# Attention: the maxima's turns half a batch later, the last weighted sums in the next batch, and the masks of the maxima added by VectorE

### What is the reference?

```python
def attention_core(q, k, v, mask):                       # per batch and head, 256 x 256 scores
    scores = q @ k.T / sqrt(8) + mask
    return softmax(scores) @ v
# l1a: rotated q and k; a row sees itself and the 128 keys before it
# l1x, l3x: k and v from the context; masks from inputs
# l2a: causal; logw = -log1p(decay[h] * log1p(dist)) is added to the scores
# l3a: causal
x = x + attention_core(layernorm(x) @ Wq, ...) @ Wo
```

### Which lines change?

- The transposes of the maxima move: the first half from head 8 to head 12 of the body, the second from head 0 to head 2 of the next; ACT's copies move from heads 9 and 1 to 13 and 3. Both now use the bank `pa`.
- The last quarter of a batch's weighted sums moves from the end of its body to head 1 of the next, and what follows it (output transposes, projection, residual) moves two heads later.
- Layer norm, transposes and projections of batch n + 3 move one to three heads earlier.
- In l1a and l3a the mask matmuls of `scores_q` go, and DVE adds the mask in the operation that takes the maximum.
- In l2a, DVE multiplies heads 3, 8 and 13 by the factor table; POOL keeps 13 heads.
- SyncE sends the first two of the three bf16 parts of q and k earlier in its list in sublayers without rotation.

```diff
@@ -134,7 +134,6 @@
         self.KC = 384 if self.causal else 512
-        self.by_matmul = self.causal and not self.alibi
@@ -202,7 +201,7 @@
         pb = ps("pb", [P, 512])
-        mTp = [bank[:, 0:S].bitcast(BF16) for bank in (pb, pa)]
+        mTp = pa[:, 0:S].bitcast(BF16)
         ut = up[:, :, :].rearrange("p (t a) (h c) -> p t (a h) c", t=TPB, c=HP)
@@ -221,7 +220,16 @@
         exp_done = count("exp_done", H)
-        weighed = count("weighed", H)
+        DVE_HEADS = (3, 8, 13)
+        POOL_HEADS = [h for h in range(H) if h not in DVE_HEADS]
+        weighed = [count("weighed_p", len(POOL_HEADS)), count("weighed_d", len(DVE_HEADS))]
+
+        def weigh(e, done, n, h):
+
+            e.wait_ge(exp_done.sem, exp_done.at(n, h + 1))
+            e.tensor_tensor(prob[:, h % 8, 0:S], prob[:, h % 8, 0:S], alw[:, h, :], ALU.mult)
+            e.tensor_tensor(prob[:, h % 8, S:384], prob[:, h % 8, S:384], alw[:, h, 0:P], ALU.mult).then_inc(done.sem, 1)
+
         av_done = count("av_done", 4)
@@ -277,8 +285,9 @@
-            def parts_to_dram(n, i):
-                for a, done in enumerate((hi_done, mid_done, lo_done)):
+            def parts_to_dram(n, i, levels=(0, 1, 2)):
+                for a in levels:
+                    done = (hi_done, mid_done, lo_done)[a]
                     sp.wait_ge(done.sem, done.at(n))
@@ -335,10 +344,13 @@
                     stacks(n + 1, (n + 1) % 2, (n + 1) // B, 1)
+                early = (0, 1) if has(n + 2) and not of(n + 2).rope else ()
+                if early:
+                    parts_to_dram(n + 2, n % 2, early)
                 if has(n):
...
                 if has(n + 2):
-                    parts_to_dram(n + 2, n % 2)
+                    parts_to_dram(n + 2, n % 2, range(len(early), 3))
                     stacks(n + 2, n % 2, (n + 2) // B, 0)
@@ -361,7 +373,7 @@
         def _(pool):
-            start(pool, [rstd_done, turned, qk_done, lo_done, va_done, *bo_done, weighed, *mask_done])
+            start(pool, [rstd_done, turned, qk_done, lo_done, va_done, *bo_done, weighed[0], *mask_done])
             for l in layers:
@@ -415,12 +427,6 @@
                     pool.tensor_copy(va[i][:, :, :, 0:DH], vt[:, :, :, :]).then_inc(va_done.sem, 1)
-
-            def weigh(n, h):
-
-                pool.wait_ge(exp_done.sem, exp_done.at(n, h + 1))
-                pool.tensor_tensor(prob[:, h % 8, 0:S], prob[:, h % 8, 0:S], alw[:, h, :], ALU.mult)
-                pool.tensor_tensor(prob[:, h % 8, S:384], prob[:, h % 8, S:384], alw[:, h, 0:P], ALU.mult).then_inc(weighed.sem, 1)
@@ -453,9 +459,9 @@
                 for h in range(H):
-                    if has(n) and of(n).alibi:
-                        weigh(n, h)
-                    if h == 6 and has(n + 3):
+                    if has(n) and of(n).alibi and h in POOL_HEADS:
+                        weigh(pool, weighed[0], n, h)
+                    if h == 4 and has(n + 3):
                         rstds(n + 3)
@@ -470,7 +476,7 @@
         def _(dve):
-            start(dve, [ln_step, rest_done, max_done, mparts_done, on_step, x_done])
+            start(dve, [ln_step, rest_done, max_done, mparts_done, on_step, x_done, weighed[1]])
             for l in layers:
@@ -516,14 +522,12 @@
                 dve.wait_ge(s1_done.sem, s1_done.at(n, h + 1))
-                if l.by_matmul:
-                    for t, (c0, c) in enumerate(l.spans()):
-                        m = dve.tensor_reduce(negm[:, t, h:h + 1], s1[h % 2][:, c0:c0 + c], AX.X, ALU.max)
-                elif l.masked:
+                if l.masked:
...
                     for t, (c0, c) in enumerate(l.spans()):
-                        add = mb[0][i][:, t, :] if l.full_mask is not None else al[:, h, S - c:S]
+                        add = (mb[0][i][:, t, :] if l.full_mask is not None else al[:, h, S - c:S] if l.alibi else
+                               g.band_q[:, S - c:S] if l.window else g.tri_q[:, S - c:S])
                         m = dve.tensor_tensor_reduce(out=shown[h % 2 * 2 + t][:, 0:c], in0=s1[h % 2][:, c0:c0 + c], in1=add, scale=1.0,
@@ -574,21 +578,23 @@
                             maxima_parts(n + 1, of(n + 1), h // HH)
-                    if h == 1 and has(n - 1):
+                    if has(n) and of(n).alibi and h in DVE_HEADS:
+                        weigh(dve, weighed[1], n, h)
+                    if h == 3 and has(n - 1):
                         outputs(n - 1)
-                    if h == 6 and has(n - 1):
+                    if h == 8 and has(n - 1):
                         residual(n - 1, (n - 1) // B)
...
                             low(n + 2, n % 2)
-                        if h == 2 and of(n + 2).rope:
+                        if h == 1 and of(n + 2).rope:
                             rest(n + 2, n % 2)
                     if has(n + 3):
+                        if h == 4:
+                            statistics(n + 3)
                         if h == 6:
-                            statistics(n + 3)
-                        if h == 8:
                             normalised(n + 3)
-                        if h == 14 and not of(n + 3).rope:
+                        if h == 13 and not of(n + 3).rope:
                             rest(n + 3, (n + 3) % 2)
@@ -650,7 +656,7 @@
                 act.wait_ge(mT_psum.sem, mT_psum.at(n, j + 1))
-                act.activation(mT[i][j][:, :], mTp[j][0:2 * HH, 0:S], ACT.Copy).then_inc(mT_done.sem, 1)
+                act.activation(mT[i][j][:, :], mTp[0:2 * HH, 0:S], ACT.Copy).then_inc(mT_done.sem, 1)
@@ -674,8 +680,6 @@
             def body(n):
-                if has(n - 1):
-                    sums(n - 1, 1)
                 for h in range(H):
@@ -683,30 +687,32 @@
                         act.activation(prob[:, h % 8, 0:of(n).KC], s2[h % 2][:, 0:of(n).KC], ACT.Exp).then_inc(exp_done.sem, 1)
-                        if h == 1:
+                        if h == 3:
                             maxima_out(n, n % 2, 1)
-                        if h == 11:
+                        if h == 10:
                             sums(n, 0)
-                    if h == 4 and has(n - 1):
+                    if h == 2 and has(n - 1):
+                        sums(n - 1, 1)
+                    if h == 6 and has(n - 1):
                         outputs(n - 1)
-                    if h == 9 and has(n + 1):
+                    if h == 13 and has(n + 1):
                         maxima_out(n + 1, (n + 1) % 2, 0)
                     if has(n + 2) and n + 2 >= 2 and of(n + 2).rope:
-                        if h == 1:
+                        if h == 0:
                             high(n + 2, n % 2, of(n + 2))
...
                     if has(n + 3):
-                        if h == 10:
+                        if h == 9:
                             transposed(n + 3)
-                        if h == 12:
+                        if h == 11:
                             projected(n + 3, (n + 3) // B)
-                        if h == (14 if of(n + 3).rope else 12):
+                        if h == (13 if of(n + 3).rope else 11):
                             projected_v(n + 3)
                         if not of(n + 3).rope:
-                            if h == 13:
+                            if h == 12:
                                 high(n + 3, (n + 3) % 2, of(n + 3))
-                            if h == 15:
+                            if h == 14:
                                 middle(n + 3, (n + 3) % 2)
@@ -726,7 +732,6 @@
                 pe.wait_ge(onT_done.sem, onT_done.at(n - 4))
-                pe.wait_ge(mT_done.sem, mT_done.at(n - 2, 1))
@@ -769,24 +774,19 @@
                     l = layers[s]
-                    m = pe.matmul(out, stack[i][:, 0, h, t * P:(t + 1) * P], stack[i][:, 1, h, 0:c], start=True, stop=not l.by_matmul)
-                    if l.window:
-                        m = add(out, g.ident_bf[:, :], g.band_q[:, S - c:S])
-                    elif l.by_matmul:
-                        m = add(out[:, c - P:c], g.ident_bf[:, :], g.tri_q[:, P:S])
+                    m = pe.matmul(out, stack[i][:, 0, h, t * P:(t + 1) * P], stack[i][:, 1, h, 0:c], start=True, stop=True)
                 m.then_inc(s1_done.sem, 1)
...
                 if j == 0:
-                    pe.wait_ge(v_done.sem, v_done.at(min(n + 1, N - 1)))
-                    pe.wait_ge(onT_done.sem, onT_done.at(n - 2))
-                else:
                     pe.wait_ge(raw_done.sem, raw_done.at(min(n + 2, N - 1)))
                     pe.wait_ge(x_done.sem, x_done.at(n - 2))
+                else:
+                    pe.wait_ge(mT_done.sem, mT_done.at(n, 1))
                 for t in range(TPB):
-                    m = pe.transpose(mTp[j][0:2 * HH, t * P:(t + 1) * P], mparts[:, j, t, :, :].rearrange("p a h -> p (a h)"), g.ident_bf[:, :])
+                    m = pe.transpose(mTp[0:2 * HH, t * P:(t + 1) * P], mparts[:, j, t, :, :].rearrange("p a h -> p (a h)"), g.ident_bf[:, :])
```

(40 more changed lines are left out.)

### Where does the old version spend its time?

The page is one execution under the profiler, slowest core; times in us unless marked ns, Lnnn a source line. Parts: engine busy times, 40 slices in busy tenths (PEclk is TensorE's granted clock), DMA queues, the critical chain, the costliest instruction groups (busy, mean ns, idle before and its releaser), DMA issues. The chain is left out here.

```text
span 2661.3 us, 50083 instructions
## 1 busy us (share of the span) xinstructions
PE 2178.3 (82%) x17039; PEld 1529.2 (57%) x17039; DVE 1578.3 (59%) x5464; ACT 1220.2 (46%) x3014; POOL 679.9 (26%) x834
## 2 busy tenths in 40 slices
PE   5858664788885997776899999999977688888898
PEld 3536543576553664554566666666655466655565
DVE  3436633556775444663777777776755566665444
ACT  3424321455666222443566666666633355555222
POOL 2121355332112001787322222232210111231000
PEclk8668877899996998898899999999988899999899
DMA  5010114333330002221000000000001233331000
GB/s 217 0 32 4 44 36 132 88 77 82 88 75 1 1 0 60 66 68 26 3 3 3 1 3 4 1 5 1 1 22 54 52 87 97 99 94 47 1 0 16
DMA packets 77930, 112.71 MB, mean 42 GB/s; under 512 B 12829, under 2 KB 57853, under 8 KB 76189
## 3 DMA queue, kind: packets, MB, share of 16 engines
q1 hardware_dynamic: 75650, 105.55, 14.3%
q0 software_dynamic: 2048, 4.20, 0.6%
HBM read 88.85 MB, written 22.18 MB: 42 GB/s over the span
## 5 line engine op out<-in xcount | busy, mean ns | idle before, releaser
L2725 ACT ACTIVATE l2x_prob<-l2x_prob,l2x_negm 128x256 f32<-128x256 f32 x512 | 254.3, 498 | 206.2 <-DVE l2x_negm L2628 206.1
L2628 DVE CUSTOM_DVE_ANT_0 l2x_prob<-l2x_s,l2x_mb 128x256 f32<-128x256 f32 x512 | 186.1, 419 | 157.0 <-PE l2x_s L2838 153.9
L2494 POOL TENSOR_TENSOR l2x_prob<-l2x_prob,l2x_rz 128x512 f32<-128x512 f32 x128 | 133.6, 1044 | 403.9 <-DVE l2x_rz L2616 403.9
L685 ACT ACTIVATE l3a_prob<-l3a_s 128x384 f32<-128x384 f32 (+1 forms) x256 | 138.5, 548 | 134.8 <-PE l3a_s L762 131.2
L685 ACT ACTIVATE l1a_prob<-l1a_s 128x384 f32<-128x384 f32 (+1 forms) x256 | 136.0, 547 | 116.9 <-PE l1a_s L762 68.3
L2640 DVE TENSOR_SCALAR l2x_probT<-l2x_pt 128x512 f32<-128x512 f32 x256 | 163.9, 681 | 0.8 <-PE l2x_pt L2851 0.8
L2838 PE MATMUL l2x_s<-l2x_qk 64*128 64x256 f32 x1024 | 146.2, 404 | 6.8 <-ACT l2x_qk L2705 4.7
L2862 PE MATMUL l2x_ob<-l2x_probT,l2x_va 128*64 128x256 f32 x1024 | 138.8, 392 | 0.0
L2851 PE MATMUL l2x_pt<-ident,l2x_prob 128*128 128x128 f32 x1024 | 132.8, 273 | 1.6 <-DVE l2x_probT L2640 1.6
L2851 PEld LDWEIGHTS l2x_pt<-ident,l2x_prob 128*128 128x128 f32 x1024 | 119.7, 141 | 15.3 <-issue 2.8
L527 DVE CUSTOM_DVE_ANT_0 turn<-l3a_s,l3a_mb 128x256 f32<-128x256 f32 x256 | 96.1, 421 | 52.1 <-PE l3a_s L772 50.9
(11 more groups left out here) (665 smaller groups left out, 5546.3 us busy)
## 6 DMA issues: line engine op xcount, KB each, us to landing
stack<-qk_parts SPq DMA_DIRECT2D x80, 288.0 KB
stack<-qk_parts SPq DMA_DIRECT2D x240, 96.0 KB
qk_parts<-l1a_parts SPq DMA_DIRECT2D x96, 64.0 KB, 2.0
qk_parts<-l3a_parts SPq DMA_DIRECT2D x96, 64.0 KB, 2.0
stack<-in_zeros SPq DMA_DIRECT2D x4, 896.0 KB
qk_parts<-l2a_parts SPq DMA_DIRECT2D x48, 64.0 KB, 2.0
area_a<-in_L_ffn_W SPq DMA_DIRECT2D x3, 1024.0 KB, 7.2
rows_out<-in_zeros SPq DMA_DIRECT2D x1, 2112.0 KB
```

The source lines that it names most:

```text
L685: act.activation(prob[:, h % 8, 0:of(n).KC], s2[h % 2][:, 0:of(n).KC], ACT.Exp).then_inc(exp_done.sem, 1)
L2628: m = dve.tensor_tensor_reduce(out=prob[:, k % 4, j, t, :], in0=s1[bank(h)][:, t * S:(t + 1) * S], in1=mb[:, i, :], scale=1.0, scalar=3e38 ...
L2725: m = act.activation(prob[:, k % 4, j, t, :], prob[:, k % 4, j, t, :], ACT.Exp, bias=negm[:, k % 2, j, t:t + 1], scale=-1.0, accum_out=row ...
```

### What were the times without the change?

| | before |
|---|---|
| median of 3 runs | 2664.9 us (2659.46 to 2666.92) |
| the profiled execution's own time | 2663.03 us |
| its span in the profile | 2661.3 us |
| its mean granted TensorE clock | 0.908 of full speed |
| PE, PEld busy | 2178.3 us (82%), 1529.2 us (57%) |
| DVE, ACT, POOL busy | 1578.3 us (59%), 1220.2 us (46%), 679.9 us (26%) |
| l1a and l1x, l2a, l3a and l3x (from the span's start) | about 490 to 815, 1051 to 1252, 2126 to 2460 us |

### What happened to the run time?

The edit saved 3.4% of the run time.

| | before | after |
|---|---|---|
| median | 2665.9 us (4 runs, 2659.46 to 2670.58) | 2574.83 us (4 runs, 2572.95 to 2578.49) |
| ratio, 95% interval | | 0.9662 [0.9638, 0.9686] |
| span of the profiled execution | 2661.3 us | 2571.0 us |
| mean granted TensorE clock | 0.908 | 0.916 |

The change saves 91 us. The next table cuts the profiled executions into the five sublayers that it touches. A stretch runs from the first maximum of a sublayer to that of the next one, in the last of a call to its last exponential; the limits are start times read from the answers by line. Behind the length stands the mean granted clock of the stretch.

A forecast was written before the change was run, and what follows sets the result against it. PE's list was taken to set the pace in most places. Gains of 35 us at the turns, 22 us in l2a, a few from the sums elsewhere and 0 to 10 from masks made about 60 us: 2605 us, range 2560 to 2655.

The forecast's parts named there:

- PE will meet part of the same lag at the next score matmuls: First-half maxima turns, 40 batches: of 69.6 us PE waits for DVE, half returns at the next scores; 35 us counted.
- The weighing in l2a: In l2a, weighted sums wait 31.1 us for POOL; with 13 of 16 heads left and later sums, 22 us gained.
- The sums' move elsewhere: In the sublayers other than l2a, moving the last weighted sums later gives a few microseconds more.
- The masks: In l1a and l3a, PE loses mask matmuls, DVE pays about 21 us per sublayer; 0 to 10 us gain together.
- The way to a slower kernel: Turned maxima's copy and transfer outlast three heads: 2 us stall in 40 batches, DVE limiting l1a and l3a, about 2685 us.

### Why was the prediction right, and where it was off?

The forecast was 2605 us with a range of 2560 to 2655 us; the time is 2574.8 us. The direction and the places were right, the gain is 91 us instead of 60.

**The main cause.** The turns of the maxima at later heads, with the input stage's earlier heads, are where most of the time came from. With these two put back and all else left as changed, the kernel took 2648.6 us: 74 of the 91 us were lost. In the five sublayers PE then idled 40.9 us more and was busy for 31.9 us more with the same matmuls, at a mean clock of 0.89 instead of 0.95 in l2a and of 0.94 instead of 1.00 in l3x. Alone on the kernel before the two bring 42 us: 17 us for the input stage, 25 us for the turns. The 74 us are not theirs alone: with the last sums moved away, the second half's turn at its old head waits 63.1 us for DVE, where it waited 18.0 us before.

**"PE will meet part of the same lag at the next score matmuls; I count half, 35 us."** The forecast took it that the 69.6 us for which PE waited at the first half's turns go, and that half of them come back as waits of the scores for DVE. They went, and with them 18.0 us at the second half's turns; but what came back was something else. The scores' waits for DVE's maxima rose by 11 us, from 4.3 to 15.3 us, and by 1.3 us where only the turns were moved. In their place came 59.1 us for the turned rows' transfer and 16.9 us for ACT's copy out of the bank that the turns now share. In sum PE waits 91.9 us around this hand-over before and 91.3 us after, so the finished kernel doesn't have the 35 us in these waits. Its idle time fell by 24.5 us in the five sublayers, and the waits that became shorter are the weighted sums' for POOL (31.1 to 13.7 us) and for ACT (15.5 to 1.7 us). The moved sums do both: they no longer fill the wait for the transfer, which is 7.8 us with the sums put back at the body's end, and they no longer wait for the other engines.

**A term left at nothing: the clock.** The forecast had not named it. The busy time of PE fell by 62.0 us, of which 27.7 us went with the mask matmuls. The other 34.3 us fell on matmuls that both kernels have, 27.2 of them in l2a and l3x, whose mean clocks rose from 0.86 and 0.95 to 0.95 and 1.00. In a body of l3x in the kernel before, the clock stood at 0.50 from about 1 us behind a wait of 2 us at the turn until about 4 us behind it, in the middle of matmul work. Twelve useless matmuls put into that wait in the kernel before, with no wait taken out of PE's list, brought 18 us, 8.8 of them in l3x, whose mean clock became 1.00 there too. Of the 21.0 us that l3x gained with the change, 11.0 are busy time and 10.0 idle time of PE; l1x, with a clock of 0.99 before, gained 9.2 us, 5.6 busy and 3.6 idle.

**The weighing in l2a: 22 us, from POOL's smaller share and the later sums.** The size was about right, but it has more causes than these two. l2a is 28.0 us shorter. Giving POOL all 16 heads again makes it 14.3 us longer; putting the last sums back at the body's end makes it 11.4 us longer; the turns and the input stage have a part in it too (10.9 us, put back). These overlap, and their sum of 36.6 us is more than the whole.

**The sums' move elsewhere: "a few microseconds more".** Wrong in sign, in the finished kernel. With the last sums put back at the end of the body l1a, l1x and l3a were 10.7 us shorter, which cancels the loss in l2a: 2575.5 against 2574.8 us. There the sums fill the time in which PE now waits for the turned rows. Without the later turns the move was not measured alone.

**The masks: 0 to 10 us, as a trade of PE's matmuls against about 21 us of DVE's time in each of two sublayers.** The size came out, partly by luck: with the masks by PE again the kernel took 9 us more, with overlapping intervals, and l1a and l3a 11.0 us. The trade was another. DVE's second instruction of 83 ns lies over its neighbours, so that adding the masks raised DVE's busy time by 1.7 us in l1a and 3.6 us in l3a; DVE is busy for 109.7 of 141.0 us in l3a, where the forecast had 137 of 164. It comes near to PE there (116.7 us) because PE's time fell. The mask matmuls, 51.2 us by their rows in l3a and 65.1 in l1a, freed PE for only 27.6 us, and 16.6 us of these came back as its idle time.

**The way to a slower kernel: a stall of up to 2 us a batch for the turned rows' transfer.** It came, 59.1 us in 40 batches or 1.5 us each, and the kernel is faster all the same. The price in the forecast (2685 us) added the stall to everything else, with DVE as a new limit. But PE had waited as long for the maxima before, and DVE's busy time in l1a and l3a hardly rose.

**What is open.** The turns and the input stage are worth 42 us alone, and the rest of the change 15 us without them; together they bring 91, so 34 us appear only when all is there. One piece of it is seen: with the turns at their old heads and the last sums moved, the second half's turn waits 45.1 us more than before (63.1 and 18.0 us). No run put the sums' move or the later steps alone into the kernel before, so how the 34 us divide between this stall, the clock and the steps moved two heads later stays open. Nor was the earlier place of SyncE's transfers tried by itself.

### What carries over to other kernels?

Where an engine meets a hand-over in its list just after the producer has started the last piece of it, move the hand-over some items later, and then look for the wait that opens further down: here as much came back, and the sums that could fill the gap waited for ScalarE and GpSimd there. Read a wait of TensorE together with the granted clock of the microseconds behind it: a wait of 2 us was followed by matmuls that took 1.7 times as long, so it cost more than its own length. And judge a part of a reordering by taking it out of the finished kernel as well as by putting it alone into the old one: here the same part was worth 74 us one way and 42 us the other.

### What did the runs show of the hardware?

The second instruction that follows each fused mask and maximum on DVE, 83 ns by its row, cost almost nothing: it begins 0.22 us after the start of an operation of 0.29 us, and the next operation begins with it (timeline of l3a, 2113.17 to 2113.39 us). 512 of them, with the masks, raised DVE's busy time by 5.3 us, where their rows add up to 42 us.

The clock is the second point. Twelve matmuls that compute nothing made the kernel before 18 us faster, 2642.0 against 2659.6 us on the same chip. In its l3x each of six waits of 2.04 to 2.05 us was followed by 3.5 to 4 us below full clock, and in l1x one of six waits of 1.86 to 1.87 us; in l2a one wait of 3.24 us was not. What else decides is not shown.

The multiplication by the factor table, given to DVE for three heads, takes DVE very different times. Rows of the timeline of DVE and of POOL (start, length):

```profile
1090.54 0.88 DVE L230 TENSOR_TENSOR l2a_prob<-l2a_prob,alibi_factor 128x256 f32<-128x256 f32 x1
...
1181.01 0.45 DVE L230 TENSOR_TENSOR l2a_prob<-l2a_prob,alibi_factor 128x256 f32<-128x256 f32 x1 [3.11 <-ACT l2a_prob L689]
```

```profile
1090.40 0.74 POOL L230 TENSOR_TENSOR l2a_prob<-l2a_prob,alibi_factor 128x256 f32<-128x256 f32 x1
...
1180.44 0.73 POOL L230 TENSOR_TENSOR l2a_prob<-l2a_prob,alibi_factor 128x256 f32<-128x256 f32 x1
```

DVE's 24 products of 128x256 range from 447 to 1008 ns, with a mean of 683 ns. The one at 1090.54 us began 0.14 us behind a product of POOL's and took 0.88 us; the one at 1181.01 us began 0.57 us behind one and took 0.45 us, although POOL was at work all the time there too. The Trainium skill, page "SBUF — State Buffer", section "Who interferes with whom", says that a product of two tensors in SBUF on VectorE contends with GpSimd's reads. The spread is compatible with that, but POOL at work does not by itself make a product long, and no run here took POOL's work away, so the cause is not shown.
